# Reordering the software pipeline of a graph attention: scores and transposes one item earlier, the mask on ScalarE

**Trace summary.** The page is one execution under the profiler, slowest core; times in us unless marked ns, Lnnn a source line. Parts: engine busy times, 40 slices in busy tenths (PEclk is TensorE's granted clock), DMA queues, the critical chain, the costliest instruction groups (busy, mean ns, idle before and its releaser), DMA issues. The chain is left out here.

```text
span 4226.1 us, 93939 instructions
## 1 busy us (share of the span) xinstructions
PE 3414.8 (81%) x20700; PEld 2626.0 (62%) x20793; DVE 2593.1 (61%) x6163; ACT 1591.1 (38%) x3137; POOL 2465.2 (58%) x2554
## 2 busy tenths in 40 slices
PE   5999999978899966676656566556666999999996
PEld 3777777755555544555544454445554888888893
DVE  5888888875666663343333343333336888888884
ACT  3666666654555551111211112111114333333334
POOL 4555555537766627777577776677762444444430
PEclk7999999988999985555656666565558999999998
DMA  3333333323333312222222222222223343333330
GB/s 118 88 99 100 100 100 100 99 71 80 81 78 77 77 39 66 68 68 68 54 75 68 67 68 55 73 68 68 68 59 89 108 110 106 111 106 111 106 90 16
DMA packets 290182, 343.52 MB, mean 81 GB/s; under 512 B 62000, under 2 KB 235219, under 8 KB 289843
## 3 DMA queue, kind: packets, MB, share of 16 engines
q0 software_dynamic: 95456, 222.83, 19.6%
q1 hardware_dynamic: 140481, 92.05, 8.2%
q10 hardware_dynamic: 54162, 27.77, 2.3%
HBM read 326.32 MB, written 16.07 MB: 81 GB/s over the span
## 5 line engine op out<-in xcount | busy, mean ns | idle before, releaser
L1287 POOL DMA_INDIRECT gath<-source_rows_narrow,gine_idx x1176 | 1145.2, 974 | 426.2 <-issue 357.5
L1335 DVE TENSOR_TENSOR vs<-psum,gath 128x512 f32<-128x512 f32 x366 | 253.2, 692 | 803.3 <-SPq L1272 669.6
L1441 POOL DMA_INDIRECT gath<-source_rows,idx_all x416 | 429.4, 1032 | 508.3 <-DVE vs L1562 352.1
L1301 PE MATMUL psum<-gine_lin,ea 32*128 32x128 f32 x2928 | 279.7, 470 | 543.6 <-DVE vs L1335 514.7
L783 POOL DMA_INDIRECT gath<-source_rows,idx_all x488 | 463.6, 950 | 377.1 <-PE psum L833 262.2
L1301 PEld LDWEIGHTS psum<-gine_lin,ea 32*128 32x128 f32 x2928 | 178.1, 287 | 642.9 <-DVE vs L1335 578.1
L1040 POOL DMA_INDIRECT gath<-source_rows_narrow,gine_idx x392 | 370.9, 946 | 193.4 <-issue 104.6
L1365 ACT ACTIVATE pm<-vs 128x512 f32<-128x512 f32 x186 | 117.1, 630 | 691.1 <-DVE vs L1335 662.7
L1466 PE MATMUL psum<-weight_all,pm 128*128 128x256 f32 x1664 | 377.2, 380 | 0.0
L1310 PE MATMUL psum<-hot,pm 128*128 128x128 f32 x1488 | 358.2, 416 | 18.9 <-ACT pm L1365 17.9
L1310 PE MATMUL psum<-lk,sm 128*128 128x128 f32 x1440 | 352.0, 421 | 3.9 <-ACT sm L1365 2.8
(11 more groups left out here) (271 smaller groups left out, 6737.5 us busy)
## 6 DMA issues: line engine op xcount, KB each, us to landing
rel<-rel_rows SPq DMA_DIRECT2D x244, 128.0 KB
ea<-in_edge_attr_tiles SPq DMA_DIRECT2D x416, 64.0 KB
gath<-source_rows_narrow,gine_idx POOLq DMA_INDIRECT x1568
ea<-in_edge_attr ACTq DMA_DIRECT2D x366, 64.0 KB
gath<-source_rows,idx_all POOLq DMA_INDIRECT x904
rel<-quad_rel_rows SPq DMA_DIRECT2D x104, 128.0 KB
source_rows<-ACC SPq DMA_DIRECT2D x12, 512.0 KB, 2.9
source_rows_narrow<-TMP SPq DMA_DIRECT2D x24, 256.0 KB, 2.3
```

Source lines behind the costliest of these rows:

```text
L1287: pool.indirect_dma_start(out=ring[:, g % RING, j, :], out_offset=None, in_=table1, in_offset=bass.IndirectOffsetOnAxis(ap=gine_idx[:, g, ...
L1301: last = e.matmul(E[:, j, :], ea[rows, s, :], gine_lin[rows, layer, :], start=True, stop=True)
L1335: v.tensor_tensor(vs[:, s, :].rearrange("p (j d) -> p j d", j=SUBS), E, ring[:, bass.ds(slot, 1), :, :].rearrange("p a j d -> p (a j) d"), ...
L1441: pool.indirect_dma_start(out=gath[:, q % 4, j, :], out_offset=None, in_=table, in_offset=bass.IndirectOffsetOnAxis(ap=quad_idx[:, q, j:j ...
```

**Old kernel.**

- time, median of 3: 4228.22 us (4227.95 to 4230.75)
- profiled execution: 4227.95 us, span 4226.1 us
- TensorE busy: 3414.8 us (81%)
- VectorE busy: 2593.1 us (61%)
- ScalarE busy: 1591.1 us (38%)
- GpSimd busy: 2465.2 us (58%)
- mean granted TensorE clock: 0.812 of full speed

**Task.**

```python
def _gatv2(x, edge_index, edge_attr, Wl, bl, Wr, br, We, att, bias_out):
    src, dst = (edge_index[0], edge_index[1])
    xl = x @ Wl + bl
    xr = x @ Wr + br
    e = edge_attr @ We
    m = xl[src] + xr[dst] + e
    m = jax.nn.leaky_relu(m, NEG_SLOPE)
    logits = m @ att
    n = x.shape[0]
    mx = jax.ops.segment_max(logits, dst, num_segments=n)
    ex = jnp.exp(logits - mx[dst])
    den = jax.ops.segment_sum(ex, dst, num_segments=n)
    alpha = ex / (den[dst] + 1e-16)
    out = jax.ops.segment_sum(xl[src] * alpha[:, None], dst, num_segments=n)
    return out + bias_out
```

**Change tried.** The order of the calls within the steps is changed, and with it the lags. On TensorE the step was weighted(n-4), scored(n-2), turned(n-3), summed(n); it becomes weighted(n-3), turned(n-2), scored(n-1), summed(n), and the block number is read inside `summed`. On ScalarE `positive_part(n)` moves from the head of the step to its end, behind `weigh(n-1)`, and `mask(n)` runs at the head. On VectorE the `mask` is gone, and `leaky(n)` moves from ahead of `new_max(n-1)` to behind `accumulate(n-3)`. One drain step is left out. ScalarE's `mask`, there before but not called, is an Abs activation with a large scale.

```diff
--- before.py
+++ after.py
@@ -1006,7 +1006,7 @@
                 with e.Fori(0, (ITEMS - 6) // 4) as k:
                     for q in range(5, 9):
                         step(looped(k, q))
-                for n in range(ITEMS - 1, ITEMS + 4):
+                for n in range(ITEMS - 1, ITEMS + 3):
                     step(known(n))
 
             def block_of(e, i):
@@ -1046,8 +1046,9 @@
 
                 @block.tensor
                 def _(e):
-                    def summed(b, i, s, turn, s4, turn4):
-
+                    def summed(i, s, turn, s4, turn4):
+
+                        b = block_of(e, i)
                         hold(e, (hot_t_done, before + i + 1), (leaked, before_h + i - 1), (w_in[s], 16 * (turn + 1 - PAIRS)))
                         e.matmul(V[s], we_parts[:, :], wrow[:, s, :], start=True, stop=False)
                         for k in range(SPLIT):
@@ -1078,16 +1079,14 @@
                         last.then_inc(o_ready, 1)
 
                     def step(at):
-                        if at(4):
-                            weighted(*at(4))
+                        if at(3):
+                            weighted(*at(3))
                         if at(2):
-                            scored(*at(2))
+                            turned(*at(2))
+                        if at(1):
+                            scored(*at(1))
                         if at(0):
-                            b = block_of(e, at(0)[0])
-                        if at(3):
-                            turned(*at(3))
-                        if at(0):
-                            summed(b, *at(0))
+                            summed(*at(0))
 
                     target.tensor(e)
                     staggered(e, step)
@@ -1139,13 +1138,15 @@
                         if ahead:
                             place_of_rows = load_place(ahead[0])
                         if at(0):
-                            positive_part(*at(0))
+                            mask(*at(0))
                         if ahead:
                             take(ahead[0], ahead[3], *place_of_rows)
                         if at(2):
                             copy_turned(*at(2))
                         if at(1):
                             weigh(*at(1))
+                        if at(0):
+                            positive_part(*at(0))
 
                     target.scalar(a)
                     take(0, 0, *load_place(0))
@@ -1158,11 +1159,6 @@
                     v.memset(zsum[:, :, :], 0.0)
                     v.memset(neg_max[:, :, :], -FLOOR).then_inc(cleared, 1)
                     v.wait_ge(cleared, number + 1)
-
-                    def mask(i, s, turn, s4, turn4):
-                        v.wait_ge(rel_in[s], 16 * (turn + 1))
-                        v.wait_ge(s_masked, before_h + i - 1)
-                        v.tensor_scalar(neg[:, s, :], rel[:, s, :], row, MASK, ALU.not_equal, ALU.mult).then_inc(negs, 1)
 
                     def make_hot_t(i, s, turn, s4, turn4):
                         v.wait_ge(rel_in[s], 16 * (turn + 1))
@@ -1207,17 +1203,15 @@
                         v.scalar_tensor_tensor(z_b, z_b, scl[s4], zi[s4], ALU.mult, ALU.add).then_inc(acc_done, 1)
 
                     def step(at):
-                        if at(0):
-                            mask(*at(0))
                         if at(-1):
                             make_hot_t(*at(-1))
                         first, last = read_blocks(at(1), at(3))
-                        if at(0):
-                            leaky(*at(0))
                         if at(1):
                             new_max(first, *at(1))
                         if at(3):
                             accumulate(last, *at(3))
+                        if at(0):
+                            leaky(*at(0))
 
                     make_hot_t(0, *place(0, 0, number))
                     staggered(v, step)
```

**Predicted.** The prediction took a VectorE-ScalarE loop to set 4.43 us per item, and the change to add the score matmul: +0.35 us over 122 items, 43 us, less 3 us of drain; 4228 + 40 = 4268 us, range 4238 to 4300.

**After the run.** The edit cost 0.82% of the run time.

| | before | after |
|---|---|---|
| time, median of 4 runs | 4228.51 us (4227.95 to 4230.75) | 4263.95 us (4260.52 to 4267.52) |
| profiled span | 4226.1 us | 4266.9 us |

The ratio is 1.0082, 95% interval 1.0068 to 1.0094: slower by 35 us.

The account below looks back on a forecast made before the run.

Parts of the forecast that it names:

- the one serial loop: Second attention: leaky, scores, maximum, exponential, positive part, leaky again; 4.34 us of work per item, 4.75 us with the engine handovers.
- four crossings between engines: Handovers from engine to engine within one round of the second attention, estimated at 0.1 us each.
- the register reads: VectorE reads between hot_t and the maximum, about as long as leaky and scores; may set the item at 4.8 or 4.85 us.
- the exponential's two short followers: Two short instructions behind the exponential, counted together with it at 0.91 us per item.
- the two branches: Ways to the maximum: hot_t and VectorE's reads, 0.6 + 1.49 us, against leaky and scores, 1.9 us.
- the pace of before: Second attention of the unchanged kernel: 122 items in about 540 us, 4.43 us each.
- the window of 540 us: Time the second attention, lines 972 to 1221, was said to take for its 122 items before the change.
- The room on ScalarE: ScalarE, busy 300 us in the second attention, has room for 88 us more, the mask at 0.72 us per item.
- TensorE's order: Scores of n taken in the very next step after leaky(n), with the maximum of n waiting for them; scores 1.02 us.
- a loop between VectorE and ScalarE: Said to set the unchanged pace of 4.43 us: leaky, masked maximum, exponential, positive part, leaky again.
- The drain: End of the second attention, shorter after the change; gives back about 3 us.

**Why the prediction was right, and where it was off.**

**The outcome.** A slowdown of 40 us, to 4268 us, was forecast; it was 35 us, to 4264 us. The main cause is the one forecast: the changed order on VectorE and ScalarE puts the score matmul, and VectorE's register reads, into the one serial loop of the stage. Leaky of an item now comes after the exponential of the item before, and the maximum must wait for that item's scores. From leaky to the maximum it was 0.61 us before; it is 2.07 us after in three items of four, held by the scores, and 2.38 us in the fourth, held by the reads. With half the score matmul and no register reads on VectorE it fell to 1.64 us in every item, and the run took 4219 us, less than the 4228 us of the kernel before beside it. What was not tried apart is leaky's new place on VectorE and positive part's on ScalarE; only the two together are shown to cost.

**The length of the loop.** The forecast added 4.34 us of work and four crossings between engines at 0.1 us each, 4.75 us in all, and 4.8 to 4.85 us if the register reads held. The changed kernel took 4.82 us an item in the mean: 4.68 us in two items of four, 4.80 in one and 5.08 in one. The parts of an item of 4.68 us, from start to start:

| | forecast, with its crossing | measured |
|---|---|---|
| leaky to scores | 0.79 us | 0.79 us |
| scores to maximum | 1.12 us | 1.28 us |
| maximum to exponential | 1.22 us | 1.13 us |
| exponential to positive part | 0.91 us | 0.81 us |
| positive part to leaky | 0.70 us | 0.67 us |
| sum | 4.74 us | 4.68 us |

The scores were taken too short (1.10 us and 0.18 us of crossing, against 1.02 and 0.1). In return one crossing was counted twice, since the 1.12 us from maximum to exponential held it already, and the exponential's two short followers overlap with positive part by 0.1 us.

**The register reads.** The forecast had them beside leaky and the scores, and they are: without the reads the stage lost 26.8 us, with half the scores 15.9 us, with both 51.5 us. But it gave the two branches as 2.09 us for the reads and 1.9 us for the scores. Measured they are 1.81 to 1.93 us for the reads in three items of four, 2.38 us in the fourth, and 2.07 us for the scores. Its two branches taken at their word would have made the loop about 4.93 us, not the 4.8 or 4.85 that it named. The reads also cost outside this branch, which it did not see: 0.12 us behind every maximum.

**How near the number came** is therefore in part luck. The loop was taken at 4.78 us and was 4.82; the pace of before was taken at 4.43 us and was 4.49, because the window of 540 us that was divided by 122 items held only some 120 of them. The two errors nearly cancel in the difference, +0.35 us forecast and +0.33 us measured.

**The room on ScalarE.** The forecast gave the 0.72 us mask no price, since ScalarE had room. That holds within some 3 us: with the mask back on VectorE, in an idle stretch and one item ahead, the kernel took 4265.8 us, though its stage was 3.4 us shorter from first leaky to last. The room is a matter of place, though. With the mask placed late instead, just ahead of leaky on VectorE, the kernel took 4593 us, and the kernel before with the mask just ahead of the exponential on ScalarE 4327 us: the mask also releases the buffer of the next load, whose consumer started 3.2 us behind the start of its issue.

**TensorE's order.** The forecast put the cause into the order of leaky and the exponential, and added that the scores are now taken in the very next step. With TensorE's order and lags alone put back the kernel took 4267 us. So the first part holds, and the second is not needed for the loss.

**What set the pace before.** Here the prediction was off: it named a loop between VectorE and ScalarE, from leaky over the exponential and positive part to leaky again. Positive part and leaky in the timeline of before:

```profile
1520.73 0.60 ACT L1135 ACTIVATE vs<-psum 128x512 f32<-128x512 f32 x1 [0.62 <-issue]
...
1521.86 0.69 DVE L1183 SCALAR_TENSOR_TENSOR lk<-psum,vs 128x512 f32<-128x512 f32 x1 [1.14 <-ACT vs L1135]
```

Positive part ended 0.53 us ahead of leaky, 0.4 us of slack even with a crossing; the last to be ready was VectorE itself, with 1.49 us from hot_t to leaky in which it reads registers. The test was the kernel before with the mask alone moved to ScalarE, one item ahead and behind the exponential: 14 us faster (ratio 0.9965, 0.9952 to 0.9977). VectorE's stream did hold the pace, though only about a third of the 0.26 us that the mask took there came back. What holds the rest was not tried. The error did not reach the sum, because that went by the pace read from the trace and not by what caused it.

**The drain.** A gain of 3 us was forecast for the step left out; from the last leaky to the last accumulate it went from 8.7 to 7.0 us, 1.7 us less. The step itself is not what gave them: with it and TensorE's order put back this stretch was 7.0 us too.

**The sum.** +0.33 us for each of 121 intervals is 39.7 us, less 1.7 us of drain, 38.0 us in the stage. The median moved by 35.4 us; the profiled pair by 40.8 us, of which about 3 us lie ahead of the stage, in unchanged code.

**What to carry to other kernels.**

- A shorter software pipeline is not a faster one. Before calls are reordered, follow one item around all engines, and count what each turn of the loop holds: whatever must end before the same call for the next item may start. Here leaky, moved behind the maximum of the item before, made a matmul of 1.1 us a member of that loop, though no engine was more than 83% busy in the stage afterwards.
- A work item moved to an idle engine is free only if it also keeps the time at which it gives its inputs back. If a double-buffered load waits for it, its place in the step counts more than its length.
- What an engine reads into registers belongs into the sum like an instruction; it shows only as idle time ahead of the next one, and may be put down to another engine that had long been done, as the 1.14 us ahead of leaky above, put down to a positive part that had ended 0.53 us earlier.

**What the runs showed of the hardware.**

Reading block numbers from SBUF into registers was dearer than I would have thought. VectorE's load of two numbers in the changed kernel:

```profile
L1171 DVEq TENSOR_LOAD <-groups_blocks x120: 520/524/537, 1001.4 to 1573.0; - x120
```

It took 524 ns in the median, ScalarE's load of two 492 ns, and TensorE's load of one 292 ns; the register arithmetic behind it comes on top. So hot_t and the next VectorE instruction stood 1.75 us apart in one item of four, and 1.21 to 1.32 us in the others when the scores were halved and no longer held that instruction. And a load of one row spread over 128 partitions (128 KB) reached its consumer 3.2 us behind the start of its issue, in both runs where that was waited for.
